# Reordering loads, norms and modulation in the second stage of an attention and mixture-of-experts block

## The edit

- The loads of experts 2 to 7 move from SyncE's queue, behind the row loads, to ScalarE's queue: expert e is issued at the start of slot e+4, after the low half of expert e-2.
- `rr` has eleven places instead of ten, and its constant fields are written quad by quad, each behind a row load three quads on, instead of in one transfer of all.
- Statistics, pow and normalisation of a quad come one slot earlier (statistics of quad s+3, pow and normalisation of quad s+2 in slot s; there is one more slot at the start).
- VectorE's modulation of quad s+1 stands between the subtraction of the softmax's maximum and its sum, instead of at the end of the slot.

```diff
--- before.py
+++ after.py
@@ -667,7 +667,7 @@
 def phase2(nc, a, out, top, sbt, sem, banks, x1_d, xs_d, keep, debug):
     ident, identb, b1t, modp, bc, wfa, con, rows, trf, bkf, w1s, s_l2, s_ws = keep
     NQ = NT // 4
-    NR = 10
+    NR = 11
     rr = sbt(top, "rr", [P, 4 * NR, RW])
     w8 = con[:, 0:4 * NE].rearrange("p (j e) -> p j e", e=NE)
     ebase = con[:, 4 * NE:8 * NE].rearrange("p (j e) -> p j e", e=NE)
@@ -725,7 +725,7 @@
     s_cn = sem("s_cn")
     s_cy = sem("s_cy")
     s_h2 = sem("s_h2")
-    s_fl = sem("s_fl")
+    s_fl = [sem("s_fl0"), sem("s_fl1")]
     s_r = sem("s_r")
     s_he = sem("s_he")
     s_qe = sem("s_qe")
@@ -750,7 +750,7 @@
     s_pl = sem("s_pl")
     s_sl = sem("s_sl")
     X, RING = banks[0:4], banks[4:8]
-    FIRST, LAST = -2, NQ + 6
+    FIRST, LAST = -3, NQ + 6
 
     order = []
     for s in range(FIRST, LAST):
@@ -766,7 +766,7 @@
         return 0 <= v < NQ
 
     def norms(s):
-        return 4 * len([v for v in range(FIRST, s + 1) if quad(v + 1) or quad(v - 4)])
+        return 4 * len([v for v in range(FIRST, s + 1) if quad(v + 2) or quad(v - 4)])
 
     w1h = sbt(p2, "w1h", [P, NE * DF], BF)
     w1l = sbt(p2, "w1l", [P, NE * DF], BF)
@@ -834,11 +834,6 @@
     with nc.Block() as blk:
         @blk.sync
         def _(sp):
-            def next_expert(e):
-                sp.wait_ge(s_wlo, e - 1)
-                sp.wait_ge(s_bx, e - 1)
-                sp.dma_start(w1s[e % 2][:, :], a["W1"][:, e * DF:(e + 1) * DF]).then_inc(s_ws[e % 2], 16)
-
             for u in range(NQ):
                 if u >= 3:
                     sp.wait_ge(s_b1, 8 * (u - 2))
@@ -847,16 +842,13 @@
                     sp.wait_ge(s_cn, u - NR + 1)
                 src = x1_d[32 * u:32 * u + 32].rearrange("(k t) b c -> (t b) k c", k=4)
                 sp.dma_start(quad_rows(u)[:, :, C:2 * C], src).then_inc(s_xq[u % 3], 16)
-                if u == 2:
+                if 3 <= u < NR + 3:
                     sp.wait_ge(s_po, 5)
-                    sp.dma_start(rr[:, :, 2 * C:4 * C], gg[:, :, :].rearrange("p a c -> p (a c)").unsqueeze(1)
-                                 .to_broadcast([P, 4 * NR, 2 * C])).then_inc(s_fl, 16)
+                    sp.dma_start(quad_rows(u - 3)[:, :, 2 * C:4 * C], gg[:, :, :].rearrange("p a c -> p (a c)")
+                                 .unsqueeze(1).to_broadcast([P, 4, 2 * C])).then_inc(s_fl[(u - 3) % 2], 16)
                 if u == 6:
                     sp.dma_start(w2[:, :, :, :], a["W2"]).then_inc(s_l3, 16)
                     sp.dma_start(b2r[:, :], a["b2"]).then_inc(s_l3, 16)
-                if u >= 11:
-                    next_expert(u - 9)
-            next_expert(7)
             sp.wait_ge(s_pz, 2)
             sp.wait_ge(s_pad, 1)
             for e in range(NE // 2):
@@ -891,14 +883,14 @@
             pool.wait_ge(s_po, 5)
             n = 0
             for s in range(FIRST, LAST):
-                if quad(s + 1) or quad(s - 4):
+                if quad(s + 2) or quad(s - 4):
                     m, r, z = mv[s % 2], rs[s % 2][:, :, :], nb[s % 2][:, :, :]
-                    if quad(s + 1):
-                        pool.wait_ge(s_b1, 8 * (s + 1) + 8)
+                    if quad(s + 2):
+                        pool.wait_ge(s_b1, 8 * (s + 2) + 8)
                     if quad(s - 4):
                         pool.wait_ge(s_b2, 8 * (s - 4) + 8)
-                    if quad(s - 1):
-                        pool.wait_ge(s_cn, s)
+                    if quad(s):
+                        pool.wait_ge(s_cn, s + 1)
                     if quad(s - 6):
                         pool.wait_ge(s_cy, s - 5)
                     pool.tensor_scalar(r, m[:, :, :, 1], EPS, None, ALU.add).then_inc(s_ln, 1)
@@ -919,7 +911,8 @@
                     pool.wait_ge(s_sl, u + 1)
                     pool.wait_ge(s_cy, u + 1)
                     pool.wait_ge(s_ix, u + 1)
-                    pool.wait_ge(s_fl, 16)
+                    if u < NR:
+                        pool.wait_ge(s_fl[u % 2], 16 * (u // 2 + 1))
                     for k in range(4):
                         t = 4 * u + k
                         pool.indirect_dma_start(out=xs_d[:, :], out_offset=bass.IndirectOffsetOnAxis(
@@ -1119,6 +1112,11 @@
             act.activation(gcol[:, 1:2], X[0][:, P:P + 1], ACT.Copy)
             act.activation(gcol[:, 2:3], X[0][:, 2 * P:2 * P + 1], ACT.Copy, scale=-1.0).then_inc(s_ao, 1)
             for s in range(FIRST, LAST):
+                e = s - 4
+                if 2 <= e < NE:
+                    act.wait_ge(s_wlo, e - 1)
+                    act.wait_ge(s_bx, e - 1)
+                    act.dma_start(w1s[e % 2][:, :], a["W1"][:, e * DF:(e + 1) * DF]).then_inc(s_ws[e % 2], 16)
                 u = s
                 if quad(u):
                     act.wait_ge(s_r, r_use[("t1", u)] + 1)
@@ -1163,7 +1161,7 @@
                         act.wait_ge(s_r, r_use[("lg", u - 1)] + 1)
                     act.activation(yT[:, :], ring("t3", u)[:, :], ACT.Identity, scale=gcol[:, 0:1], bias=gcol[:, 1:2])\
                         .then_inc(s_ye, 1)
-                u = s + 1
+                u = s + 2
                 if quad(u) or quad(s - 4):
                     act.wait_ge(s_ln, norms(s))
                 if quad(u):
@@ -1272,6 +1270,18 @@
                                           X[h][:, 0:P].rearrange("p (j k) -> p j k", j=4),
                                           mx[:, 4 * h:4 * h + 4].unsqueeze(2).to_broadcast([P, 4, 32]),
                                           ALU.subtract).then_inc(s_dd, 1)
+                u = s + 1
+                if quad(u):
+                    v = h2[u % 7][:, :, :]
+                    dve.wait_ge(s_cn, u + 1)
+                    if u >= 7:
+                        dve.wait_ge(s_u, u - 6)
+                        dve.wait_ge(s_he, u - 6)
+                    dve.tensor_tensor(v, hc[u % 2][:, :, :], modp[:, C:2 * C].unsqueeze(1).to_broadcast([P, 4, C]),
+                                      ALU.mult).then_inc(s_h2, 1)
+                    dve.wait_ge(s_h2, 2 * u + 1)
+                    dve.wait_ge(s_do, 1)
+                    dve.tensor_tensor(v, v, modp[:, 0:C].unsqueeze(1).to_broadcast([P, 4, C]), ALU.add).then_inc(s_h2, 1)
                 u = s - 1
                 if quad(u):
                     dve.wait_ge(s_ex, u + 1)
@@ -1297,24 +1307,12 @@
                     dve.tensor_copy(quad_rows(u)[:, :, 4 * C:RW].bitcast(I32), rows[:, 4 * u:4 * u + 4].unsqueeze(2))\
                         .then_inc(s_ix, 1)
                     dve.tensor_copy(slot[:, 4 * u:4 * u + 4], top1[:, :]).then_inc(s_sl, 1)
-                u = s + 2
+                u = s + 3
                 if quad(u):
                     dve.wait_ge(s_xq[u % 3], 16 * (u // 3 + 1))
                     if u >= 2:
                         dve.wait_ge(s_ln, norms(s - 1))
                     stats(quad_rows(u)[:, :, C:2 * C], 0, u, mv[(s + 1) % 2], s_b1)
-                u = s + 1
-                if quad(u):
-                    v = h2[u % 7][:, :, :]
-                    dve.wait_ge(s_cn, u + 1)
-                    if u >= 7:
-                        dve.wait_ge(s_u, u - 6)
-                        dve.wait_ge(s_he, u - 6)
-                    dve.tensor_tensor(v, hc[u % 2][:, :, :], modp[:, C:2 * C].unsqueeze(1).to_broadcast([P, 4, C]),
-                                      ALU.mult).then_inc(s_h2, 1)
-                    dve.wait_ge(s_h2, 2 * u + 1)
-                    dve.wait_ge(s_do, 1)
-                    dve.tensor_tensor(v, v, modp[:, 0:C].unsqueeze(1).to_broadcast([P, 4, C]), ALU.add).then_inc(s_h2, 1)
                 u = s - 5
                 if quad(u):
                     dve.wait_ge(s_r, r_use[("lg", u)] + 1)
```

## What the kernel has to compute

```python
x = x + ga * attn(layernorm(x) * (1 + ca) + sa)        # 16 heads, RoPE, window 32
h = layernorm(x) * (1 + cb) + sb
y = layernorm(h + mha(h, Wqkv, bqkv, Wo, bo)) * g1 + be1
idx = argmax(y @ Wg.T)                                  # one of 8 experts a row
moe = relu(y @ W1[idx] + b1[idx]) @ W2[idx] + b2[idx]   # W1: 128 x 512, W2: 512 x 128
x = x + gb * (layernorm(y + moe) * g2 + be2)
```

## Where the time went without the edit

| | before |
|---|---|
| time, median of 3 runs | 1361.47 us (1360.69 to 1365.01) |
| profiled execution, its own time | 1357.76 us |
| its span in the profile | 1356.0 us |
| busy: TensorE / VectorE / ScalarE / GpSimd | 85% / 66% / 69% / 63% |
| 925 to 1050 us: busy TensorE of each 25 us | 12.8, 15.4, 12.8, 12.7, 15.2 us |
| 875 to 925 us: busy TensorE of each 25 us | 20.3, 22.5 us |

### One profiled run, no edit

The page is one execution under the profiler, slowest core; times in us unless marked ns, Lnnn a source line. Parts: engine busy times, 40 slices in busy tenths (PEclk is TensorE's granted clock), DMA queues, the critical chain, the costliest instruction groups (busy, mean ns, idle before and its releaser), DMA issues. The chain is left out here.

```text
span 1356.0 us, 50482 instructions
## 1 busy us (share of the span) xinstructions
PE 1148.8 (85%) x18097; PEld 974.7 (72%) x18097; DVE 888.6 (66%) x4031; ACT 931.9 (69%) x3429; POOL 859.3 (63%) x685
## 2 busy tenths in 40 slices
PE   4999999999999999999999994786456873588991
PEld 2788888888888888888888883565355673477881
DVE  6778777777777877777877662575345644177774
ACT  2888888988898888898888883574334541355551
POOL 3787677687777777777768563233323556168886
PEclk7999999999999999999999997797667865799996
DMA  6866666666665666666666655502211226775300
GB/s 186 216 161 167 160 153 166 159 161 155 164 162 146 171 160 151 161 169 147 168 153 157 182 142 154 159 19 80 81 63 66 87 78 173 198 222 142 109 31 24
DMA packets 108615, 189.87 MB, mean 140 GB/s; under 512 B 19135, under 2 KB 49602, under 8 KB 108241
## 3 DMA queue, kind: packets, MB, share of 16 engines
q1 hardware_dynamic: 100368, 164.57, 47.0%
q0 software_dynamic: 7424, 21.02, 4.3%
q10 hardware_dynamic: 576, 1.05, 0.3%
HBM read 36.57 MB, written 29.93 MB: 49 GB/s over the span
## 5 line engine op out<-in xcount | busy, mean ns | idle before, releaser
L548 POOL TENSOR_TENSOR qk<-mm,sw 128x1024 f32<-128x1024 f32 x128 | 304.0, 2375 | 128.5 <-DMA sw<-mm 128.1
L632 ACT ACTIVATE pr<-sm,mn 128x96 f32<-128x96 f32 x1024 | 368.6, 371 | 0.3 <-DVE mn L468 0.3
L456 DVE TENSOR_TENSOR mm<-bank,cos 128x512 f32<-128x512 f32 x256 | 175.4, 685 | 173.9 <-PE bank L306 163.9
L554 POOL TENSOR_TENSOR pr<-pr,ri 128x768 f32<-128x768 f32 x128 | 188.2, 1470 | 69.7 <-DVE ri L477 68.0
L632 ACT ACTIVATION_READ_ACCUMULATOR pr<-sm,mn 128x1 f32 x1024 | 202.7, 198 | 0.0
L468 DVE CUSTOM_DVE_ANT_0 sm<-bank,msk 128x96 f32<-128x96 f32 x1024 | 192.0, 252 | 5.3 <-PE bank L330 5.3
L457 DVE TENSOR_TENSOR mm<-bank,sin 128x512 f32<-128x512 f32 x256 | 174.1, 680 | 0.0
L346 PE MATMUL bank<-pT,vw 96*64 96x64 f32 x4096 | 147.5, 225 | 0.0
L316 PEld LDWEIGHTS bank<-wo,ot 128*128 128x128 f32 x1024 | 133.4, 191 | 14.3 <-ACT ot L641 3.2
L346 PEld LDWEIGHTS bank<-pT,vw 96*64 96x64 f32 x4096 | 129.8, 138 | 15.2
L623 ACT ACTIVATE pT<-bank 96x512 f32<-96x512 f32 x256 | 137.4, 589 | 0.0
(11 more groups left out here) (195 smaller groups left out, 2373.4 us busy)
## 6 DMA issues: line engine op xcount, KB each, us to landing
sw<-mm SPq DMA_DIRECT2D x512, 128.0 KB, 2.4
vw<-vn SPq DMA_DIRECT2D x128, 192.0 KB, 2.5
rr<-sorted_scratch SPq DMA_DIRECT2D x72, 256.5 KB
vw<-vn SPq DMA_DIRECT2D x128, 128.0 KB, 2.3
vw<-vn SPq DMA_DIRECT2D x96, 64.0 KB, 2.2
rr<-gg SPq DMA_DIRECT2D x1, 5120.0 KB, 22.6
xt<-in_x SPq DMA_DIRECT2D x16, 256.0 KB, 5.1
x_scratch<-x SPq DMA_DIRECT2D x16, 256.0 KB, 2.7
```

The lines of the kernel that those rows point to most:

```text
L456: dve.tensor_tensor(mm[s % 2][:, 0, j, :], PJ[u % 2][:, :], cos[:, :], ALU.mult)
L548: pool.tensor_tensor(qk[i % 2][:, :, 32:], mm[i % 2][:, 0, :, :], sw[i % 2][:, :, :], ALU.add)\
L554: pool.tensor_tensor(t, t, ri[i % 2][:, :].unsqueeze(2).to_broadcast([P, 8, WK]), ALU.mult)\
L632: ins = act.activation(pr[i % 2][:, h, p, :], ms_[i % 2][:, h, p, :], ACT.Exp, scale=-1.0, bias=mn[i % 2][:, h, p:p + 1], accum_out=sums[i ...
```

## A guess before measuring

The prediction took TensorE's waits for W1 in five lockstep slots of the second stage as the bound. Its terms, -56 - 11 + 3 = -64 us, with the constant fields neutral, gave 1297 us, range 1279 to 1311.

## Timing with the edit

Run time went down by 3.6%.

| | before | after |
|---|---|---|
| time, median | 1360.88 us (10 runs, 1355.36 to 1365.01) | 1311.00 us (10 runs, 1304.42 to 1318.09) |
| ratio | | 0.9638 (95% interval 0.9611 to 0.9666) |
| profiled execution: its own time, span | 1357.76, 1356.0 us | 1317.31, 1315.5 us |

The change takes 49.9 us off.

What follows compares the result with a forecast made beforehand.

Steps and rivals of the forecast that it cites:

- The cause: Second stage, five slots: TensorE's 54.5 us of W1 waits come from SyncE's queue order; ScalarE's earlier loads remove them, minus 56 us.
- The strongest rival: Second stage: scatter and row load really set the 24.4 us slots; nothing regained, about 1369 us; chance of slower 0.03.
- five slots at 13.1 us: Second stage: the five 24.4 us slots shrink to the unstalled 13.1 us each, 65.5 us instead of 121.8, minus 56 us.
- The order of norms and modulation: Second stage: doing them a slot earlier cuts ScalarE's wait for turned rows, 1 us in some ten slots, minus 11 us.
- ScalarE's new wait: Start of six slots: ScalarE waits for VectorE's low half and issues the W1 load, 0.5 us exposed each, plus 3 us.

## Looking back

### Why the prediction was right in its cause and 14 us too low

The forecast was 1297 us; 1311.0 us were measured, 49.9 us less than before (1360.9), where -64 was forecast.

**The cause was right.** The main cause of the gain is that TensorE's waits for an expert's W1, 54.5 us in five slots, are gone. With the W1 loads alone moved to ScalarE's queue the kernel took 1327.9 us, 0.9746 of the time before, and the five slots fell from 121.8 to 84.2 us.

**The strongest rival fell.** The forecast named as the way to slower that the long slots were really set by scatter and row load. With ScalarE's W1 loads the five slots fell to 84.2 us although the row loads waited for the same scatters.

**But it isn't the queue that is needed.** The forecast put the gain down to the queue alone and passed over the eleventh place of the row ring, which the diff shows as one number. That number alone gave 1327.0 us (0.9728), the wait of TensorE gone too; with all of the change but the W1 loads' move the kernel took 1312.7 us (0.9657), against 0.9638 for all of it, with overlapping intervals. A W1 load stands behind a row load, and with eleven places that row load waits for a scatter that is a slot older. Of the two cures one is enough.

**The step that failed: five slots at 13.1 us.** The sum took the length of an unstalled slot from the two slots ahead of the stalled ones and set 65.5 us for the five. They took 83.1 us in the profiled execution, 17.6 us more, and slots 12 to 14, which the sum left alone, went from 38.3 to 44.7 us. In the four other kernels without the W1 wait that keep all scatters and all instructions, the five slots took 72.2 to 84.2 us and slots 12 to 14 45.8 to 55.8 us; where the five were shorter, the next three were longer, and the eight together took 124.6 to 130.0 us in all of them (after: 127.8). The slots that served as a measure carry few scatters: the first is issued in the second of them. In the stalled slots the scatters ran while TensorE waited for its W1 (8 us with TensorE at 0.00 busy and a DMA share of 0.43). The wait had covered what the scatters cost. With it gone, the scatters fall on TensorE's 32x32 groups; such a group needed 1.29 us for 128 matmuls before, and one after needed 4.7 us, its last 18 matmuls broken into pieces of 2 to 5 with 0.40 to 0.49 us between. Scatters need not make a slot long, though: slots 12 to 14 of before carried them too and took 12.8 us each.

**What the scatters cost, shown from two sides.** Without the scatters the five slots took 62.2 us, 12.4 each, even less than the forecast's 65.5. With all scatters, but a quarter of the instructions in these groups at the same number of columns, they took 64.0 us and the kernel 1283.3 us; up to 8 us of that can be the shorter groups themselves. So the five slots get long where scatters and dense groups come together; it cost about 20 us in them here, and over slots 7 to 14 about 30 us (127.8 us against 95.5 without scatters and 99.4 with a quarter of the instructions, the shorter groups counted in). Against the kernel without scatters TensorE stood idle 7.1 us more in the five slots, and its 20 matmuls of 512 columns took 6.2 us more, at a granted clock of 0.75 against 0.87 over these slots.

**What the breaks are not.** The two runs were made to test whether the scatters hold up the loading of TensorE's instructions. For most of the breaks the traces speak against that. In the kernel with the W1 loads alone moved, one group of 128 ran like this:

```profile
943.86 0.60 PE L1035 MATMUL bank<-fpt,fv 32*32 32x32 f32 x47
944.88 0.19 PE L1035 MATMUL bank<-fpt,fv 32*32 32x32 f32 x1 [0.42 <-issue]
945.60 0.27 PE L1035 MATMUL bank<-fpt,fv 32*32 32x32 f32 x5 [0.52 <-issue]
...
950.10 0.82 PE L1035 MATMUL bank<-fpt,fv 32*32 32x32 f32 x56 [0.53 <-issue]
```

GpSimd's first scatter instruction, then all that the DMA queues moved between 944.27 and 950.90 us (packets, MB, share):

```profile
944.28 1.08 POOL L917 DMA_INDIRECT sorted_scratch<-rr,slot  x1 [1.43 <-DVE slot L1296]
```

```profile
q0 software_dynamic: 320, 1.05, 41.5%
```

These are scatter packets; there is no packet of instructions among them, so the group ran on to its end, break by break, from instructions that were there already. The breaks set in with GpSimd's instruction at 944.28, before the first scatter packet: none moves up to 945.7. Counted over the second stage of the kernel without scatters, these groups have 7 breaks of over 0.3 us (from start to start of two instructions), 9.7 us in all, and all 7 lie a multiple of 256 TensorE instructions apart. After the change 7 breaks (9.9 us) lie at such places, and 36 more (22.7 us) lie elsewhere, 26 of them with no packet in TensorE's instruction queue. So there are two kinds: pauses for a block of instructions, about 10 us with the scatters and without, and the short breaks, which come with the scatters alone. What holds TensorE in the short ones stays open, and so does whether the recording of so many short instructions has a part in them.

The Trainium skill, "Runtime: NRT & Kernel Launch", section "Instruction fetch mechanics", says that an engine's sequencer fetches its program in blocks of 16 KiB (256 instructions) through its own DMA queue while it executes, and that crossing a block's boundary is mostly hidden. The profile agrees on the block: TensorE's queue shows 2.42 MB in 148 packets, 16.4 KB each, and 24 packets less in the kernel with 6,144 instructions less, 256 for each. That the crossing is mostly hidden holds here only in part: of some 32 crossings within these dense groups (16 quads, two groups of 256 instructions each) 7 show as pauses in the kernel without scatters, 9.7 us together, one with TensorE's matmuls idle for 2.19 us.

**The order of norms and modulation: right in size, as far as it can be told apart.** Forecast were 11 us less, spread over some ten slots. Eleven places alone gave 0.9728, eleven places with the new order and the split fields 0.9657, some 10 us less (the intervals, 0.9686 to 0.9769 and 0.9618 to 0.9697, just overlap); no run has the new order without the split fields. It comes in the first five slots, 51.4 us before, 44.0 after and 40.5 in two other kernels with the new order, and not in ten.

**ScalarE's new wait: costs nothing that can be measured.** Forecast were 3 us more. It stands in the trace with 5.4 us ahead of `hT`, but with a third W1 buffer, which takes it away, the kernel took 1315.3 us (0.9680), not less than the change. So the slots' length did not hang on it.

What stays open: the runs of after differ among themselves more than those of before (1304 to 1318 against 1355 to 1365 us), and how the scatters fall in with the dense groups in each, and so why slots 12 to 14 of before were short with them, was not followed.

### What to carry to other kernels

A long wait also hides what runs beneath it: before a slot without the wait is priced, look at what GpSimd and the DMA do during the wait, and allow for it on top of a slot without a wait. Even a slot that carries the same traffic is no safe measure: slots 12 to 14 of before took 12.8 us each with their scatters, and slots 7 to 11 after the change 16.6 us. When a load is late because of its place in a queue, look for what the transfer ahead of it waits for; one more buffer there may do the same as another queue. Many small matmuls close together are better made wide where the mathematics allows it, if GpSimd issues scatters at the same time.

### What was not expected of the hardware

TensorE ran 128 matmuls of 32x32 with their weight loads in 1.29 us while no scatter ran. While GpSimd issued scatters (four of 128 rows of 2,052 bytes for a quad), a like group went on in pieces of 2 to 5 matmuls with 0.40 to 0.49 us of idle time between, from GpSimd's first scatter instruction on (938.73 us; the first piece ended at 938.91, and no DMA packet moved up to 940.3). Other transfers made no such breaks: from 948.79 on a group of 128 went through in 1.48 us while 504 packets of row, field and W1 loads moved.

Such breaks cost more than their own time. The granted clock was 0.99 in the 4 us ahead of one of them, 0.86 during it and 0.50 in the 4 us after it. Behind the breaks of a later group (959.3 to 962.7 us) four 512-column matmuls took 3.61 us at a granted clock of 0.54, instead of 1.98 us at 1.00 one slot earlier:

```profile
950.20 1.98 PE L994 MATMUL bank<-hT,wfa 128*128 128x512 f32 x4
963.47 3.61 PE L994 MATMUL bank<-hT,wfa 128*128 128x512 f32 x4
```

The Trainium skill, "TensorE: Matmul & The Clock Gate", section "HAM oscillation — how this bites in real kernels", describes a kernel in which waits between bursts of matmuls let each burst start at half the clock; this trace shows the same fall, though the breaks here come from issue and not from a wait for data.
